# A depthwise 31 x 31 convolution: the order of the low half of the tables, the staging and the rounding

**Trace summary.** One profiled execution on the slowest core, in us unless ns is written; L12 is line 12 of the kernel. 1 busy time (PEld: TensorE's weight loads), 2 busy tenths in 40 slices (PEclk: granted clock), 3 DMA queues, 4 the chain that ended last, 5 costly groups with the idle time before them and its releaser, 6 DMA issues.

```text
span 5333.2 us, 226529 instructions
## 1 busy us (share of the span) xinstructions
PE 4974.6 (93%) x94480; PEld 3790.7 (71%) x94480; DVE 3913.0 (73%) x6720; ACT 3700.2 (69%) x5814; POOL 4118.5 (77%) x5198
## 2 busy tenths in 40 slices
PE   5998999899599999999999999999999999999998
PEld 5888888888366666666666666666666666666665
DVE  5887888788367777777777777777777777777775
ACT  4666666665367777777777777777777777777776
POOL 5777777777468888888887888888888888888886
PEclk9999999999589999999999999999999999999999
DMA  5555555554456666666766666666666766666663
GB/s 153 158 153 159 148 154 154 157 149 125 95 131 148 144 149 149 148 146 146 149 146 142 146 147 149 149 147 146 147 148 145 149 149 145 146 150 148 148 148 78
DMA packets 1141628, 772.15 MB, mean 145 GB/s; under 512 B 470084, under 2 KB 1075364, under 8 KB 1140612
## 3 DMA queue, kind: packets, MB, share of 16 engines
q1 hardware_dynamic: 1111428, 718.95, 59.8%
q0 software_dynamic: 29184, 38.71, 2.6%
HBM read 439.84 MB, written 317.39 MB: 142 GB/s over the span
## 4 chain that ended last, share of the span: by engine, by line
PE 43%; DMA 11%; SPq 9%; POOL 4%; issue 3%; DVE 2%; ACT 2%; DVEq 0%; ACTq 0%; POOLq 0%
PE ps_ring L1081 12%; DMA b_q_st<-row_maxima 11%; PE ps_pv L1153 7%; PE ps_ring L1164 5%; SPq L731 4%; PE ps_s L1107 3%; PE ps_t L1107 3%; PE ps_ring L1090 3%; POOL b_outs L832 2%; PE ps_xc L1222 2%; SPq L717 2%; PE ps_ring L1091 2%; PE ps_ring L1092 2%; SPq L723 1%; PE ps_ring L1196 1%
## 5 line engine op out<-in xcount | busy, mean ns | idle before, releaser
L970 DVE TENSOR_REDUCE b_mx<-ps_s 113x12 f32<-113x588 f32 x1024 | 780.8, 763 | 114.1 <-PE ps_s L1107 113.8
L777 POOL TENSOR_TENSOR b_mid_lo<-b_mid,b_mid_hi 128x392 fp32r<-128x392 f32 x768 | 789.8, 1028 | 43.3
L452 PE MATMUL ps_m<-blocks_hi,toep_hi 128*128 128x384 f32 (+2 forms) x1920 | 667.2, 347 | 117.3 <-POOL blocks_lo L228 117.3
L228 POOL TENSOR_TENSOR blocks_lo<-staged,blocks_hi 128x448 fp32r<-128x448 f32 x384 | 539.0, 1435 | 281.7 <-ACT blocks_hi L300 279.6
L871 ACT ACTIVATE b_probs_t<-ps_t 128x588 f32<-128x588 f32 x1024 | 664.0, 648 | 103.9 <-PE ps_t L1107 103.0
L1153 PEld LDWEIGHTS ps_pv<-b_vd,b_probs_t 128*49 128x49 f32 x24576 | 610.0, 126 | 160.3 <-issue 151.4
L832 POOL TENSOR_TENSOR b_outs<-b_y,b_xs 96x392 f32<-96x392 f32 x256 | 317.0, 1238 | 498.0 <-DVE b_y L1053 498.0
L1153 PE MATMUL ps_pv<-b_vd,b_probs_t 128*49 128x18 f32 x24576 | 660.6, 199 | 0.2 <-issue 0.2
L452 PE MATMUL ps_m<-blocks_hi,toep_lo 128*128 128x384 f32 (+2 forms) x1920 | 650.3, 339 | 0.0
L452 PE MATMUL ps_m<-blocks_lo,toep_hi 128*128 128x384 f32 (+2 forms) x1920 | 650.1, 339 | 0.0
L885 ACT ACTIVATE b_mid<-ps_ring,b_cols 128x392 f32<-128x392 f32 x768 | 423.6, 585 | 166.3 <-PE ps_ring L1092 163.0
(11 more groups left out here) (157 smaller groups left out, 12823.8 us busy)
## 6 DMA issues: line engine op xcount, KB each, us to landing
toep<-filters_padded SPq DMA_DIRECT2D x384, 312.5 KB, 5.7
stacked_qk<-b_planes SPq DMA_DIRECT2D x512, 220.5 KB, 3.2
b_q_st<-stacked_qk SPq DMA_DIRECT2D x512, 220.5 KB, 4.4
b_k_st<-stacked_qk SPq DMA_DIRECT2D x512, 220.5 KB, 5.7
stacked_qk<-b_planes SPq DMA_DIRECT2D x512, 147.0 KB, 2.7
stacked_qk<-b_planes SPq DMA_DIRECT2D x512, 73.5 KB, 2.1
b_xs<-x_scratch SPq DMA_DIRECT2D x224, 147.0 KB, 2.9
out<-b_outs SPq DMA_DIRECT2D x224, 147.0 KB, 3.3
```

What stands on the lines that cost most here:

```text
L228: pool.tensor_tensor(blocks_lo[:, c % 2, q, :], staged[:, q, :, :, :].rearrange("p b e n -> p (b e n)"), blocks_hi[:, c % 2, q, :].bitcast ...
L452: ins = pe.matmul(to, taps[:, c % 2, q, NDX // 2 + dx, :], data[:, c % 2, q, at], start=(dx == 0 and data is blocks_hi and taps is toep_hi ...
L777: pool.tensor_tensor(mid_lo[:, m, :], mid[:, m, :], mid_hi[:, m, :].bitcast(F32), ALU.subtract).then_inc(S["mid_split"], 1)
L970: dve.tensor_reduce(mx[0:rows_q, :].rearrange("q (e m p) -> q e m p", e=2, p=PAIRS)[:, :, :, p], ps_s[0:rows_q, :, 0:HPAIR * TOK].rearrang ...
```

**Timings so far.**

| what | value |
|---|---|
| time, median of 3 | 5351.27 us (5339.06 to 5351.59) |
| profiled execution: time, span | 5335.0 us, 5333.2 us |
| TensorE matmul, whole span | 4974.6 us busy (93%) |
| 200 to 1200 us: TensorE, VectorE, ScalarE, GpSimd | 904.00, 809.34, 643.84, 716.64 us busy |
| 200 to 1200 us: granted clock | 0.96 |
| `toep_lo` L379, one set, 200 to 1250 us | 1405 ns |
| `toep_hi` L290, one set | 749 ns |
| `blocks_hi` L300, one set | 569 ns |
| `blocks_lo` L228, one set | 1436 ns |
| first two stagings L347, L349 | 619, 624 ns |
| last four stagings L354 to L357 | 376 to 383 ns each |
| one pass of `stats` or `x_stats` (two each) | 2450 ns |

**Reference program.**

```python
x = x + conv31x31_depthwise(group_norm(x), weight) + bias   # x: 32 x 96 x 56 x 56, weight: 96 x 1 x 31 x 31
x = x + window_vit(group_norm(x), ...)                      # 7 x 7 windows, shifted by 3
```

**Modification.** VectorE forms the low tables of channel c + 1 before it stages that channel, with a wait of its own for the products of channel c - 1. ScalarE rounds the tables of channel c + 2 at the end of turn c, each set after the product of that set of channel c; before, it rounded those of channel c + 1 at the head of turn c.

```diff
@@ ScalarE
             for g, ch, c in slots():
-                if 0 <= c + 1 < C:
-                    act.wait_ge(t_loaded[(c + 1) % GC], 16 * NS * ((c + 1) // GC + 1))
-                    after(act, m_ps, NS * c)
-                    for q in range(NS):
-                        act.activation(toep_hi[:, (c + 1) % 2, q].rearrange("p a (y x) -> p a y x", x=BC),
-                                       toeplitz(toep[:, (c + 1) % GC, q, :]), ACT.Copy).then_inc(t_high, 1)
                 if 0 <= c < C:
                     act.wait_ge(m_ps, NS * c + PLUS + 1)
...
                 if ch == 2 and g + 1 < GROUPS:
                     x_stats(g + 1)
+                if 0 <= c + 2 < C:
+                    act.wait_ge(t_loaded[(c + 2) % GC], 16 * NS * ((c + 2) // GC + 1))
+                    for q in range(NS):
+                        after(act, m_ps, NS * c + q + 1)
+                        act.activation(toep_hi[:, (c + 2) % 2, q].rearrange("p a (y x) -> p a y x", x=BC),
+                                       toeplitz(toep[:, (c + 2) % GC, q, :]), ACT.Copy).then_inc(t_high, 1)
@@ VectorE
                 if 0 <= c + 1 < C:
-                    stage(c + 1)
+                    after(dve, m_ps, NS * c)
                     for q in range(NS):
                         dve.wait_ge(t_high, NS * (c + 1) + q + 1)
                         dve.tensor_tensor(
...
                             ALU.subtract).then_inc(t_split, 1)
+                    stage(c + 1)
```

**Effect.** The kernel now needs 1.1% less time.

| | before | changed |
|---|---|---|
| time, median | 5345.17 us (4 runs, 5330.57 to 5351.59) | 5285.16 us (4 runs, 5270.82 to 5293.94) |
| ratio | | 0.9889, 95% interval 0.9857 to 0.9921 |
| profiled execution, span | 5333.2 us | 5292.1 us |
| one group of three channels, mean in the steady part | 40.96 us | 39.10 us |
| `toep_lo`, one set, 200 to 1250 us | 1405 ns | 1025 ns |

What follows compares the result with a forecast made beforehand. The prediction took a loop between VectorE and GpSimd to set each group, shrinking from 40.4 to about 39.4 us. Over 31 groups that gave some 30 us, with the window pass unchanged: 5320 us, range 5260 to 5390.

Steps and rivals of the forecast that it cites:

- taking the two apart: Turn 0: low tables and low blocks seldom meet; before, four took 6.51 and 6.25 us together, otherwise 3.38 and 4.44.
- VectorE's wait of 7.4 us: VectorE's 7.43 us wait for GpSimd's low blocks; turn 2's low tables use part of it, starting at T + 15.5.
- that path: After turn 2's staging, ScalarE's next rounding runs to about T + 29.2, then turn 0's low tables end at T + 32.6.
- The places in the loop: Times after normalizing starts: low tables end at 32.6, low blocks start at 34.5 and end at 39.0 to 39.5 us.
- The way to the other side: Low tables and low blocks overlap as before: 3 us more per group, loop 42.4, about 5415 us; chance of slower 0.23.
- the group before: Length of one group in the unchanged kernel, taken as about 40.4 us from 1,050 us for 26 waits.
- The group after: Length of the VectorE and GpSimd loop in the changed kernel, put at about 39.4 us per group.
- The bound on the gain: TensorE's own work, 40.4 less 3.4 us idle per group, was said to limit the gain to about 105 us.

**Why the prediction was right, and where its size was off.**

The kernel works through groups of three channels, one turn (0, 1, 2) per channel on every engine, and once per group GpSimd normalizes the next group; below, places in a group are us after that normalizing starts. The main cause of the measured gain: VectorE's low tables and GpSimd's low blocks, both subtractions of two inputs, slow each other when they run at once, and the new order takes them apart. Before, four sets of low tables took 6.5 us beside four low blocks of 6.25 us; in the changed kernel they come one after the other in turn 0, in 3.03 and 4.52 us. Over the steady part the mean fell from 1405 to 1025 ns for one table set and from 1436 to 1207 ns for one block set. That cuts the loop of VectorE, ScalarE and GpSimd that sets a group of three channels from 40.96 to 39.10 us, and the first pass by 50.3 us.

- That the gain comes from taking the two apart was forecast from the rows of one group, and it is shown. With GpSimd's subtraction replaced by an operation of one input, no shorter (1477 ns), the old order ran at 36.93 us per group and the new order at 38.88. The change wins 1.1% where the slowing exists and loses 1.0% where it doesn't (ratios to the kernel before of 0.9788 in the old order and 0.9889 in the new). Two more signs: with the low tables first in turns 0 and 1 only, so that VectorE's wait stays unfilled, a group still took 39.25 us; and in the kernel before itself the groups in which the two overlap less in turn 0 (4.95 us for four table sets in place of 6.5) are the short ones, 39.7 us in place of 41.2 to 41.5.
- That low tables cannot fill VectorE's wait of 7.4 us from its start, since their rounding stands behind ScalarE's sums, was right: they start at 15.4 against 15.5 forecast, and the staging of turn 2 comes later than before, at 20.0 (forecast 20.2). That is not what the change pays. With the low tables first in turn 2 alone, and the staging first in the other two, both stand in the same places, and still the kernel took 5241.97 us, a ratio of 0.9817, and 37.23 us per group. The change pays with the staging of turn 0, which now stands behind low tables that wait for ScalarE's rounding: it starts at 32.4, and at 26.6 with the swap in turn 2 alone. The forecast had that path in its sum, but not that it could be left out for a gain of 1.9 us more.
- The places in the loop came out within 0.3 us: low tables of turn 0 end at 32.5 (forecast 32.6), low blocks start at 34.4 (34.5) and end at 38.9 (39.0 to 39.5). GpSimd's own low blocks set the next normalizing, as forecast: the normalizing waits for them in 27 groups of 27.
- The way to the other side, 3 us more per group if the two overlapped as before, did not come: the overlap went in turn 0, and in turn 2 it fell to a part (4.65 us for four sets).
- The size was off. The forecast was a gain of about 30 us, and 60 us were measured between the medians (ratio 0.9889). The term that was mis-sized is the group before. I took 40.4 us, from 26 waits in 1,050 us, and the mean spacing is 40.96 us (39.6 to 41.5 us; the group read closely, 39.7 us, was one of the short ones, while the overlap of 6.51 us put into the sum came from the long one ahead of it). A count of whole events in a window is off by up to one event, which is 1.6 us per group here, as large as the gain in question. The group after was put at about 39.4 us and is 39.10. With 40.96 - 39.10 = 1.86 us, 31 groups give 58 us; in the profiled executions the stretch from the first clearing to the last is 53.5 us shorter, and the first pass 50.3 us, since the first clearing came 3.2 us later.
- ScalarE's part of the change had no term in the forecast, and rightly: alone it gave a ratio of 1.0008 (0.9988 to 1.0029), and VectorE's part alone gave 0.9897, all of the effect.
- The bound on the gain, TensorE's own work of 37.0 us per group or some 105 us in all, does not hold. With the low tables first in turn 2 alone, the clearing ahead of the normalizing, the stores after the low blocks of turn 1 and one table load ahead of the loads of x, a group took 35.55 us and the ratio was 0.9697. TensorE was busy 904.00 us of 1,000 before, so 37.0 us per group, and 983.37 us in that kernel, so 35.0 us, at granted clocks of 0.96 and 1.00 of 2.4 GHz. The forecast took this busy time as fixed. By an estimate from these rows the clock accounts for 4% of 37.0, or 1.5 of the 2.0 us; the rest is open.

What stays open is why the low blocks of the kernel before start later, against the low tables, in every fourth group; no run was made on it.

**What to carry to other kernels.**

Where VectorE and GpSimd both run operations of two inputs from SBUF, compare the same instruction's time beside different neighbours in the trace before judging an order of work: here it was 0.76 to 1.63 us for one and the same shape, and that decided the sign of the change. Read a loop as times against one event and follow it once round, and take its length from the spacing of that event over many groups, not from a count in a window. Choose the turn in which work is moved: low tables ahead of the staging in the one turn where VectorE had waited gave 1.8%, and in all three turns 1.1%, since in another turn the staging then stood behind a rounding that it does not need.

**What the runs showed of the hardware that was not expected.**

A VectorE subtraction of two inputs (128x640 from SBUF) took 0.76 us a set with GpSimd idle (3.03 us for four) and 1.63 us beside GpSimd's subtraction of two inputs (6.51 us for four). GpSimd's subtraction took 1.13 us with no low table beside it (4.52 us for four) and 1.56 us with them (6.25 us for four). Beside GpSimd operations of one input four sets took 3.38 us (normalizing, kernel before) and 3.39 us (multiplication by a constant), but up to 4.17 us in the changed kernel's turn 1, again beside the normalizing. The loss is not spread evenly: of the four sets beside the multiplication three took 0.81 to 0.82 us each, as with GpSimd idle, and one took 1.17. GpSimd lost too: four multiplications took 5.24 us with no low table beside them and 6.30 us with them.

The Trainium skill, SBUF — State Buffer, section "SBUF: two separate sides", describes the pair of ports that the two engines share as an exclusive lock, held for the whole instruction, which a VectorE operation with two SBUF inputs needs against any GpSimd operation that reads SBUF. The trace agrees that both engines slow down, and that single instructions are held while others run at full speed. It does not agree that one engine stands wholly still: the low tables and low blocks of two inputs together took 6.93 us from the first start to the last end (709.46 to 716.39), less than the 3.03 + 4.52 = 7.55 us of one after the other, and with the multiplication 6.30 us, less than 3.03 + 5.24 = 8.27 us.

GpSimd's multiplication of one input was no faster than its subtraction of two: 1.31 us a set against 1.13, both with no low table beside them, at the same 128x448. It saved nothing on GpSimd itself; it did for VectorE. The number of inputs is not what sets GpSimd's time here: the first normalizing instruction of a group, also of one input, took 1.09 us for 96x896, twice the elements per partition. It writes plain fp32 where the other two write fp32r; no run tells whether that is the reason.
